# A Mamba block in FP32: decay matmuls as two 64-column blocks, and the gate moved into the second stage

### What does this kernel compute?

```python
zxbcdt = layernorm(u) @ in_proj_w.T          # z (1024), x, B, C, dt
...
scores = CB[..., None] * Lmat * dtc[:, :, None, :, :]   # decay matrix, 128 x 128 for each head and chunk
y = jnp.einsum('bcijh,bcjhp->bcihp', scores, xc)
...
y = y + jnp.einsum('bcin,bchpn->bcihp', Cc, prevs) * jnp.exp(A_cs)[..., None]
...
y = _ssd(xh, dt, A, Bm, Cm) + xh * D[:, None]
y = y * jax.nn.silu(z)
y = y * jax.lax.rsqrt(jnp.mean(y * y, axis=-1, keepdims=True) + EPS) * norm_w
return y @ out_proj_w.T
```

### What was edited?

The decay matmul is issued as two matmuls of 64 weight columns each; their outputs go to partitions 0 to 63 and 64 to 127 of the same PSUM columns. SiLU of z and the product with y leave the first stage: z is stored raw to a new DRAM tensor, the second stage loads it into `z_in`, applies SiLU there (`open_gate` on ScalarE) and multiplies (`gate_y` on VectorE) one unit ahead. To make room in SBUF, the normalised x of the second stage goes into the part of `y_in` that has been read.

```diff
@@ phase1, tensor
                     for h in range(QUAD):
                         hh = q * QUAD + h
                         o = (hh % 8) * HD
-                        ins = pe.matmul(ps_i[:, o:o + HD], e_buf[:, c, q, h, :],
-                                        xdt[:, hh * HD:(hh + 1) * HD], start=True, stop=True)
+                        for s in range(2):
+                            rows = slice(s * HD, (s + 1) * HD)
+                            ins = pe.matmul(ps_i[rows, o:o + HD], e_buf[:, c, q, h, rows],
+                                            xdt[:, hh * HD:(hh + 1) * HD], start=True, stop=True)
                     ins.then_inc(intra_ps.sem, 1)
@@ phase1, sync
+                def store_z(u):
+                    wait(sp, z_copied, u, CH * G2)
+                    sp.dma_start(zg_v[u.b, u.it], zs[:, u.b]).then_inc(z_stored[u.b].sem, 16)
...
                 def step(u):
                     load(u.ahead(2))
+                    store_z(u)
                     store(u, 0)
@@ phase1, scalar
-                def silu_z(u):
-                    wait(act, z_copied, u, CH * G2)
-                    act.activation(zs[:, u.b], zs[:, u.b], ACT.Silu).then_inc(zs_ready.sem, 1)
@@ phase1, vector, finish
-                    dve.tensor_tensor(y[:, c, :], y[:, c, :], xd[:, :], ALU.add).then_inc(y_skip.sem, 1)
-                    wait(dve, y_skip, u, c + 1)
-                    if c == 0:
-                        wait(dve, zs_ready, u, 1)
-                    dve.tensor_tensor(y[:, c, :], y[:, c, :], zs[:, u.b, c, :], ALU.mult
-                                      ).then_inc(y_ready.sem, 1)
+                    dve.tensor_tensor(y[:, c, :], y[:, c, :], xd[:, :], ALU.add).then_inc(y_ready.sem, 1)
@@ phase2, sync, load_y
-                    wait(sp, yT_ps, u.back(2), 4)
+                    wait(sp, xT_ps, u.back(2), CH)
                     wait(sp, rms_step, u.back(2), 4)
                     sp.dma_start(y_in[:, u.b], y_v[u.it, u.b]).then_inc(y_loaded[u.b].sem, 16)
+                    wait(sp, y_gated, u.back(1), CH)
+                    sp.dma_start(z_in[:, :, :], z_v[u.it, u.b]).then_inc(z_loaded[u.b].sem, 16)
@@ phase2, scalar, at the end of each step
+                def open_gate(u):
+                    if not u.exists():
+                        return
+                    act.wait_ge(z_loaded[u.b].sem, (u.it + 1) * 16)
+                    act.activation(z_in[:, :, :], z_in[:, :, :], ACT.Silu).then_inc(z_open.sem, 1)
@@ phase2, vector, between split_low_rank and output(u, 1)
+                def gate_y(u):
+                    if not u.exists():
+                        return
+                    dve.wait_ge(y_loaded[u.b].sem, (u.it + 1) * 16)
+                    wait(dve, z_open, u, 1)
+                    for c in range(CH):
+                        dve.tensor_tensor(y_in[:, u.b, c, :], y_in[:, u.b, c, :], z_in[:, c, :], ALU.mult
+                                          ).then_inc(y_gated.sem, 1)
```

More of the change, by code:

```diff
@@ L127, in inverse_root, with phase1 @@
     pool.tensor_tensor(out, out, power_t, ALU.pow).then_inc(ready.sem, 1)
-def phase1(nc, x, w_in, conv_w, conv_b, dt_bias, a_log, d_skip, ident_d, tri_d, acs_d, yg):
+def phase1(nc, x, w_in, conv_w, conv_b, dt_bias, a_log, d_skip, ident_d, tri_d, acs_d, yg, zg):
     with ExitStack() as ctx:
@@ L257, in phase1 @@
         z_copied = sig("z_copied", CH * G2)
-        zs_ready = sig("zs_ready", 1)
+        z_stored = [sig(f"z_stored{b}", 8) for b in range(2)]
         cb_ps = sig("cb_ps", CH)
@@ L273, in phase1 @@
         xd_ready = sig("xd_ready", CH)
-        y_skip = sig("y_skip", CH)
         y_ready = sig("y_ready", CH)
@@ L278, in phase1 @@
         yg_v = yg.rearrange("b (i c p) d -> b i c p d", c=CH, p=P)
+        zg_v = zg.rearrange("b (i c p) d -> b i p c d", c=CH, p=P)
         X_ORDER = ([("x", i) for i in range(PAIRS)] + [("dt", 0)] + [("z", i) for i in range(CH * G2)]
@@ L345, in _ @@
                     sp.wait_ge(y_stored[c].sem, 16 * UNITS)
+                for b in range(2):
+                    sp.wait_ge(z_stored[b].sem, 16 * ITERS)
             @block.gpsimd
@@ L362, in step @@
                             wait(pool, x_tok_ready, u, PAIRS)
-                        wait(pool, y_skip, u, c)
+                        wait(pool, y_ready, u, c)
                         pool.tensor_tensor(
@@ L678, in z_copy @@
                     wait(act, z_ps, u, i + 1)
-                    wait(act, y_ready, u.back(2), CH)
+                    if not (isinstance(u.it, int) and u.it == 0):
+                        act.wait_ge(z_stored[u.b].sem, u.it * 16)
                     act.activation(zs[:, u.b, c, g * 512:(g + 1) * 512], x_bank(u, ("z", i))[:, :],
                                    ACT.Copy).then_inc(z_copied.sem, 1)
-                def silu_z(u):
-                    wait(act, z_copied, u, CH * G2)
-                    act.activation(zs[:, u.b], zs[:, u.b], ACT.Silu).then_inc(zs_ready.sem, 1)
                 def decay_exp(u, c, q):
@@ L713, in step @@
                         raw_copy(n, 4)
-                    silu_z(u)
                     if more:
@@ L1042, in _, with phase2 @@
                 over_units(dve, step)
-def phase2(nc, x, yg, norm_w, w_out, w_fc, w_proj, u_t, v_lr, fast_bt, gate, ident_d, out):
+def phase2(nc, x, yg, zg, norm_w, w_out, w_fc, w_proj, u_t, v_lr, fast_bt, gate, ident_d, out):
     with ExitStack() as ctx:
@@ L1284, in phase2 @@
         y_in = sb("y_in", [P, 2, CH, DI])
+        z_in = sb("z_in", [P, CH, DI])
         x1 = sb("x1", [P, 2, CH, DM])
@@ L1287, in phase2 @@
         yT_lo = sb("yT_lo", [P, MI, TOK], F32R)
-        xn = sb("xn2", [P, CH, DM])
         xnT_hi = sb("x2T_hi", [P, KD, TOK], F32R)
@@ L1294, in phase2 @@
         y_loaded = [sig(f"y_loaded{s}", 8) for s in range(2)]
+        z_loaded = [sig(f"z_loaded{s}", 8) for s in range(2)]
+        z_open = sig("z_open", 1)
+        y_gated = sig("y_gated", CH)
         xr_loaded = [sig(f"xr_loaded{s}", 8) for s in range(2)]
@@ L1325, in phase2 @@
         y_v = yg.rearrange("b (i s c p) d -> (b i) s p c d", s=2, c=CH, p=P)
+        z_v = zg.rearrange("b (i s c p) d -> (b i) s p c d", s=2, c=CH, p=P)
         out_v = out.rearrange("b (i s c p) d -> (b i) s c p d", s=2, c=CH, p=P)
@@ L1383, in transpose_y @@
                     if i == 0:
-                        pe.wait_ge(y_loaded[u.b].sem, (u.it + 1) * 16)
+                        wait(pe, y_gated, u, CH)
                     if i < 2:
@@ L1411, in transpose_xn @@
                     for k in range(KD):
-                        ins = pe.transpose(ps_t[c][:, k * P:(k + 1) * P], xn[:, c, k * P:(k + 1) * P],
+                        ins = pe.transpose(ps_t[c][:, k * P:(k + 1) * P],
+                                           y_in[:, u.b, 0, c * DM + k * P:c * DM + (k + 1) * P],
                                            ident[:, :])
@@ L1514, in step @@
                             x_high(n, c)
+                    open_gate(n.ahead(1))
                 u0 = Unit(0, 0)
+                open_gate(u0)
                 for i in range(4):
@@ L1520, in _ @@
                     x_high(u0, c)
+                open_gate(u0.ahead(1))
                 over_units(act, step)
@@ L1524, in _ @@
             def _(dve):
+                def gate_y(u):
[6 more added lines that the diff above has]
+                                          ).then_inc(y_gated.sem, 1)
                 def mean_square(u):
                     b = u.b
-                    dve.wait_ge(y_loaded[b].sem, (u.it + 1) * 16)
+                    wait(dve, y_gated, u, CH)
                     for c in range(CH):
@@ L1571, in normalise @@
                     for c in range(CH):
-                        dve.tensor_scalar(xn[:, c, :], x1[:, b, c, :], mv[:, b, c, 0:1],
+                        dve.tensor_scalar(y_in[:, b, 0, c * DM:(c + 1) * DM], x1[:, b, c, :], mv[:, b, c, 0:1],
                                           rstd[:, b, c:c + 1], ALU.subtract, ALU.mult
@@ L1632, in step @@
                         split_low_rank(n)
+                    gate_y(n.ahead(1))
                     output(u, 1)
@@ L1640, in _ @@
                 u0 = Unit(0, 0)
+                gate_y(u0)
                 for i in range(4):
@@ L1652, in _ @@
                 split_low_rank(u0)
+                gate_y(u0.ahead(1))
                 ternary_proj(2)
@@ L1699 @@
     yg = nc.dram_tensor("gated_dram", [BATCH, SEQ, DI], F32, kind="Internal").ap()
+    zg = nc.dram_tensor("gate_in_dram", [BATCH, SEQ, DI], F32, kind="Internal").ap()
     out = nc.dram_tensor("out_dram", [BATCH, SEQ, DM], F32, kind="ExternalOutput").ap()
@@ L1702 @@
     phase1(nc, d["x"], d["w_in"], d["conv_w"], d["conv_b"], d["dt_bias"], d["a_log"], d["d_skip"],
-           d["ident"], d["tri"], acs, yg)
-    phase2(nc, d["x"], yg, d["norm_w"], d["w_out"], d["w_fc"], d["w_proj"], d["u_t"], d["v_lr"],
+           d["ident"], d["tri"], acs, yg, zg)
```

(1 more changed line is left out.)

### What does the profiler show before the change?

How to read it: one execution, slowest core, us unless ns; L and a number is a source line. 1 busy time by engine, 2 the same in 40 slices (tenths; PEclk the granted TensorE clock), 3 DMA queues, 4 the chain that set the end, 5 groups by cost and what they waited for, 6 DMA issues and landing times. The chain is left out here.

```text
span 3100.8 us, 54184 instructions
## 1 busy us (share of the span) xinstructions
PE 3018.5 (97%) x18908; PEld 2608.5 (84%) x18908; DVE 2214.0 (71%) x4141; ACT 1725.9 (56%) x3519; POOL 300.3 (10%) x260
## 2 busy tenths in 40 slices
PE   8999999999999999999679999999999999999999
PEld 7888888888888888888458988988988988988988
DVE  6999999999999999999675555545545545545544
ACT  5888788887888878878622332322323323323323
POOL 0111111111111111111000000000000000000000
PEclk8999999999999999999789999999999999999999
DMA  3122212212212221221510110110110110110110
GB/s 112 69 76 96 93 51 96 96 55 89 96 55 89 96 71 73 96 87 56 187 55 31 52 54 30 51 54 30 51 54 28 53 54 27 54 49 33 54 40 15
DMA packets 64913, 201.91 MB, mean 65 GB/s; under 512 B 9600, under 2 KB 11008, under 8 KB 56080
## 3 DMA queue, kind: packets, MB, share of 16 engines
q1 hardware_dynamic: 64800, 200.74, 18.1%
HBM read 149.86 MB, written 50.86 MB: 65 GB/s over the span
## 5 line engine op out<-in xcount | busy, mean ns | idle before, releaser
L1431 PE MATMUL q<-x2T_hi,fc 128*128 128x256 f32 x2048 | 519.0, 287 | 2.3 <-ACT r L1499 1.3
L1432 PE MATMUL q<-x2T_lo,fc 128*128 128x256 f32 x2048 | 508.1, 282 | 0.0
L1443 PE MATMUL q<-proj,r_hi 128*128 128x512 f32 x1024 | 408.6, 399 | 0.0
L1443 PE MATMUL q<-proj,r_lo 128*128 128x512 f32 x1024 | 404.3, 395 | 0.0
L858 DVE SCALAR_TENSOR_TENSOR acc<-raw,cw,acc 128x256 f32<-128x256 f32 x960 | 393.3, 480 | 3.4 <-ACT acc L654 3.4
L109 PE MATMUL ps_x<-xnT_hi,w_hi 128*128 128x256 f32 x1280 | 390.4, 305 | 1.5 <-DVE xnT_lo L802 1.5
L1431 PEld LDWEIGHTS q<-x2T_hi,fc 128*128 128x128 f32 x2048 | 388.3, 190 | 3.0 <-ACT r L1499 1.6
L1432 PEld LDWEIGHTS q<-x2T_lo,fc 128*128 128x128 f32 x2048 | 388.7, 190 | 0.0
L109 PE MATMUL ps_x<-xnT_hi,w_lo 128*128 128x256 f32 x1280 | 362.5, 283 | 0.0
L695 ACT ACTIVATE e_buf<-e_buf,cum 128x128 f32<-128x128 f32 x1024 | 325.6, 393 | 66.2 <-DMA e_buf<-acs_dram 66.2
L109 PE MATMUL ps_x<-xnT_lo,w_hi 128*128 128x256 f32 x1280 | 362.3, 283 | 0.0
(11 more groups left out here) (188 smaller groups left out, 6444.7 us busy)
## 6 DMA issues: line engine op xcount, KB each, us to landing
e_buf<-acs_dram SPq DMA_DIRECT2D x64, 1024.0 KB, 5.8
gated_dram<-y SPq DMA_DIRECT2D x64, 512.0 KB, 2.6
y_in<-gated_dram SPq DMA_DIRECT2D x32, 1024.0 KB, 6.1
x_in<-x_dram SPq DMA_DIRECT2D x32, 512.0 KB, 4.8
x<-x_dram SPq DMA_DIRECT2D x32, 512.0 KB, 3.7
out_dram<-o_buf SPq DMA_DIRECT2D x64, 256.0 KB, 2.0
fc_src<-w_fc_dram SPq DMA_DIRECT2D x4, 1024.0 KB, 7.8
proj_src<-w_proj_dram SPq DMA_DIRECT2D x4, 1024.0 KB, 16.1
```

Source lines behind the costliest of these rows:

```text
L1431: pe.matmul(dst, w, xnT_hi[:, k, :], start=(k == 0), stop=False)
L1432: pe.matmul(dst, w, xnT_lo[:, k, :], start=False, stop=False)
L1443: ins = pe.matmul(ps_d[c][:, :], t[:, f, c * P:(c + 1) * P], proj[:, f, :], start=(f == 0 and t is r_hi), stop=(f == MF - 1 and t is r_lo))
```

### What were the times without the change?

| | before |
|---|---|
| median of the timed runs | 3101.79 us |
| the profiled execution | 3102.59 us |
| its span in the trace | 3100.8 us |
| TensorE (PE) busy | 3018.5 us (97%) |
| its weight loads (PEld) busy | 2608.5 us (84%) |
| VectorE (DVE) busy | 2214.0 us (71%) |
| ScalarE (ACT) busy | 1725.9 us (56%) |
| mean granted TensorE clock | 0.985 |
| DMA | 201.91 MB, mean 65 GB/s |

### Faster or slower?

The kernel needs nearly the same time, 0.19% more.

The kernel after takes 3108.44 us, the median of nine runs (3105.64 to 3110.74), against 3102.19 us before: 1.0019 times as long, 95% interval 1.001 to 1.0028. It is slower by 6 us, where 66 us less were forecast. The profiled execution has a span of 3104.8 us against 3100.8 us.

A forecast was written before the change was run, and what follows sets the result against it. It took TensorE to bound both stages, with DVE the next limit. Of 95 us given back, 72 us would count, and the new start adds 6 us: 3102 - 72 + 6 = 3036 us, 8 times in 10 between 3003 and 3080 us.

The forecast's parts named there:

- the 72 us forecast: First stage: three quarters of the 95 us of TensorE given back by the decay matmuls reach the end, 72 us.
- The price of the new matmuls: First stage, decay matmuls: a pair about 0.06 us, a head 0.12 instead of 0.215 us, about 95 us over 1024 heads.
- The rival that it named, loads that take turns: Decay matmuls: 64-column loads take turns, a pair costs 0.11 us, nothing won, about 3114 us; chance of slower 0.07.
- 2.45 us a unit less on DVE as room: First stage: DVE loses two products of 1.23 us a unit, 79 us over 32 units, and so makes room.
- The second step that failed: Second stage: SiLU and product fall beside longer TensorE work; only the start is exposed, about 6 us.
- the new start: Start of the second stage: SiLU and two products, 4.4 us, and part of a load are exposed, about 6 us.
- The remark that the stores and loads of z run while DMA is mostly idle: Both stages: the extra stores and loads of z run while DMA is mostly idle; no time put down for them.

### Why was the prediction wrong?

The main cause of the measured 6 us: the first stage won 21.0 us instead of the 72 us forecast, since the time freed on TensorE and DVE turned into waits, and the second stage lost 25.0 us instead of 6 us, since the product with the gate was put on the path to TensorE's next work. -21.0 + 25.0 = 4.0 us is the difference of the two traces' spans.

The price of the new matmuls was right. The forecast said that two 64-column blocks side by side load and compute at the same time, a head costing 0.12 us instead of 0.215 us, 95 us in all; the records show 0.119 us. The rival that it named, loads that take turns, did not come true; that the time came out near the 3114 us that it gave has other causes. Here the trace decides against a sentence of the Trainium skill: the page "TensorE: Matmul & The Clock Gate", section "Part 3: Packing small matmuls — row/col tiling", says that a weight load overlaps running matmuls only when its row group differs. (The same section also has the load pulled ahead where it goes to the background weight buffer, and with that the trace agrees.) The two column blocks use the same rows. In the warm-up 128 moving columns on one place take 0.109 us, so 64 should take about 0.055 us, an estimate from that row; a pair of records, one on each block, takes 0.060 us in all, and next to no time is left for loads that wait for the matmuls.

The step that failed first was that three quarters of the gain would reach the end, 72 us. It took TensorE's 1370 busy us of 1400 as the one bound and 2.45 us a unit less on DVE as room; the three quarters were worked out from no row. With the blocks alone the kernel took 3100.0 us against 3101.9 us, no change that can be measured (TensorE's granted clock, 0.98 there against 1.00 before, may hide some 10 us of gain, an estimate); with the gate moved alone and the old matmuls, 3135.6 us, with the first stage 6 us longer. Both together shortened the first stage by 21 us. So TensorE and the ring of DVE and ACT (convolution, SiLU, decay exponentials, mask, and back through the sums to the next convolution) stood at nearly one height, and neither could be lowered alone. What was left of the gain then met two limits that no sum of busy times shows. One is ACT's chain: from the last convolution to the mask it takes 13.2 us a unit, before as after, and where DVE used to arrive with it, it now waits 1.15 us, 35.7 us in all. With four ReLUs merged into one in the second chunk, which leaves three of four heads without their own bias, that wait went to 3.5 us and the kernel took 3054.1 us. The other is the turn of the loop, the jump back after two units: DVE's wait there grew from 3.4 to 4.7 us, 17.3 us in all. It ended 8.8 us after the loads of decay rows were issued, before as after, and DVE, one product lighter, only arrived earlier. So each of the two products taken from DVE in a unit turned into a wait, the first for ACT and the second, every other unit, at the turn. With the load of the second chunk's decay rows held back past the turn the wait fell to 1.9 us and the kernel took 3067.1 us; its first stage is 60.7 us shorter than before the change, most of the 72 us forecast.

The profile calls the wait at the turn "issue", with no releaser. The trace shows for what DVE waits: with each of these waits one packet of 8 KB arrives on the instruction queue, and DVE goes on 1.7 us after its end, be the wait 1.9, 3.4 or 4.7 us long. The Trainium skill, page "Runtime: NRT & Kernel Launch", section "Instruction fetch mechanics", says that a taken branch to a page that is not at hand forces a DMA fetch before the engine can go on. The trace agrees with it. That the packet comes late because it queues behind the other transfers fits the DMA engines' share of busy time, 0.92 to 0.98 in the waits of 3.4 and 4.7 us and 0.01 in the wait of 1.98 us, but no run moves the fetch alone, so this last link is argued.

The second step that failed was "SiLU and product fall beside a TensorE that has far longer work; only its start is exposed". A whole unit has far longer work, but the place where the product was put has not: behind the low-rank split, with TensorE at its last 16 matmuls, 3.7 us, while DVE needs 1.8 us for the split and 2.4 us for the two products. TensorE's next transposes wait for them in every unit, which became 47.50 us instead of 46.81 us. With SiLU and product moved ahead, between the two residuals, where DVE had 3.4 us to spare, the unit was 46.80 us and the kernel took 3087.9 us, 20.6 us less. The 6 us put down for the new start were too much: the first transposes of y came 2.3 us later than before, counted from the end of the first stage.

The remark that the stores and loads of z run while DMA is mostly idle held for what they cost: with the store of z moved to another time the kernel took 3105.6 us, and with the loads of z in place the second stage ran at its old pace. As a mean it hid what mattered: the DMA engines were busy for 0.23 of the first stage, but for 0.92 of a wait at the turn, both in the kernel before.

### What carries over to other kernels?

Before a freed engine is counted as a gain, follow one unit round: who hands to whom, and does the next engine arrive at the same moment? An engine that is 98% busy beside one that is 92% busy can be half of a ring, and then lightening either alone buys waits. Work that is moved "off the critical path" is to be placed by what the bottleneck still has in hand at that very point, read as distances between starts, and loop turns deserve a look of their own, since what DMA does at that time can lengthen them.

### What did the runs show of the hardware that was not expected?

- The wait of DVE at the turn of the loop is no constant: 3.4 us before, 3.2 us with the blocks alone, 4.7 us after, 5.1 us with the gate moved alone, 4.8 us with the store of z moved, 3.2 us with ACT's chain shortened and 1.9 us with the load of decay rows moved, in kernels whose loop on DVE is the same but for two products. It ends 1.7 us after a packet on the instruction queue in all of them. Moving one load of 1 MB, and what stands behind it in the queue, changed it most.
- GpSimd's skip product (x times D) takes 2.94 us where DVE still multiplies by the gate in the first stage, and 1.90 us where it doesn't. Groups by line and form, 600 to 1000 us, of the run with the blocks alone, then of the run with the gate moved alone:

```profile
L365 POOL TENSOR_TENSOR xd<-x_tok,d_b 128x1024 f32<-128x1024 f32 x18 | 52.9, 2941 | 95.5 <-DVE y L938 95.5
```
```profile
L372 POOL TENSOR_TENSOR xd<-x_tok,d_b 128x1024 f32<-128x1024 f32 x18 | 34.3, 1904 | 110.8 <-DVE y L939 110.8
```

The matmuls have no part in it. The longer skip product itself cost nothing, since GpSimd waits for DVE most of the time. But DVE pays as well: its product `xdt` (x times dt), 1.22 us long, takes 2.73 us before and 2.95 us after whenever it starts while a skip product runs, and then ends 1.08 us after that one does. Between 100 and 1420 us that happens 16 times in the kernel before and 15 times in the kernel after, some 24 and 26 us of DVE in all, so it is no part of the difference. The two engines hold each other up here, and in these cases the product that starts later is the one that is stretched; what they share is not isolated by any run.
